# Source rows gathered into whole records and scattered from there, GpSimd's loops of the first stages written out

## The chip, the cores and the metric

The kernel runs on one core of a Trainium2 chip. The time is the device time of one execution in microseconds (us). The engines are TensorE (PE; its weight loads are shown as PEld), VectorE (DVE), ScalarE (ACT), GpSimd (POOL) and SyncE (SP). They run their own instruction streams and wait for each other on semaphores. Sixteen DMA engines move data; SP and ACT issue plain DMAs, POOL issues the indirect ones.

## What is computed

```python
# x [100000, 64] f32, src and dst [50000] int32, dst sorted
def gnn0(x, W, b, edge_index):                 # src is the target here, dst the neighbour
    tgt, src = edge_index
    edge = jnp.concatenate([x[tgt], x[src] - x[tgt]], axis=1)
    h = jax.nn.relu(edge @ W + b)
    return jnp.maximum(jax.ops.segment_max(h, tgt, num_segments=x.shape[0], ...), 0.0)

def gnn1(x, edge_index, W1, b1, W2, b2):
    row, col = edge_index
    deg = segment_sum(ones, col);  dis = deg ** -0.5 (0 where deg is 0)
    norm = dis[row] * dis[col]
    coeffs = softmax(W2 @ relu(W1 @ [x.mean(axis=0), mean, std, N, E] + b1) + b2)
    result, tx = coeffs[0] * x, x
    for k in range(1, 6):
        tx = segment_sum(norm[:, None] * tx[col], row)
        result = result + coeffs[k] * tx
    return result

edge_index = stack([src, dst])
x = layernorm(x + gnn0(x, ...))
x = layernorm(x + gnn1(x, ...))
```

The edges come ordered by `dst`, and both sums run over `src`. So the kernel first sorts the edges by `src`.

## The kernel before

Everything that the change touches is in `count_and_place`, which sorts the 50,000 edges. An edge is one lane of a tile of 128 edges; there are ET = 392 tiles, in EB = 98 batches of four. A node number is split into a high part `hi` (which of 250 rows) and a low part `lo` (which of 400 columns), and one-hot vectors of the two, multiplied on TensorE, add to a table of all nodes. The function has five parts, each a block of its own, with a barrier of all engines behind it.

**Preparing (to 24.05 us).** `ids` are loaded and transposed, DVE computes `recs` (the two node numbers of each edge), `hi`, `lo`, and `x_at`, the row of `x` that an edge needs, as an unsigned integer (L303).

**Counting (24.05 to 325 us).** 98 batches. For each, DVE writes the one-hot tiles `ohp` (L377) and `ohc` (L379, two per tile), ACT writes `far` (L409, four) and `ohd` (L414), PE multiplies them into `cps` (L454, 16 matmuls). Two slots of each tile alternate. Beside this, rows of `x` are fetched: in each batch ACT copies two columns of `x_at` into a small tile `at_x` (`fetch`, L403), POOL issues two indirect gathers from it into `rows_x` (L394), and ACT copies the two gathered rows of each lane into `edge_x` (L427). Before its next `fetch` on a slot ACT waits until the gathers of the former one have landed (`gathered`), and POOL waits for `at_ready` and `kept`. SP fills the record table `rec` with zeros, 24 pieces, one for each time that `kept[0]` goes up.

**Classifying (325 to 633 us).** 98 batches again, with the other two tiles of each batch gathered in the same way (L553, L562, L580). DVE does the most here (L491 to L524), ACT computes `dist_f` and `hiT_f`, PE looks up and adds.

**Prefix sums (633 to 674.6 us).** DVE alone, for the most part. `onesc`, a tile of ones, is an operand of the scans (L658).

**Placing (674.6 to 1339.8 us).** 98 turns, one for each batch, again with two slots. In a turn:

- SP loads `hibc` and `srcbc`, each one row of node numbers broadcast to all lanes (`rows`, L748), and, in between, carries `x` through SBUF to write it out with five more columns (`widen` loads `wide`, `widened` stores it to `x_ext`). Its order in a turn is rows, store, load, and each waits for its own semaphores: rows for `rows_used` (DVE) and `dist_done` (ACT) of its slot, the store for `wide_ready` (ACT), the load for the former store from that slot.
- DVE compares (`ranks`, L787, four), adds up the position (`pos`, L819), writes one-hot tiles (L797, L798) and picks from PE's result (`pick`, L810, four). The first needs the rows of its slot.
- ACT copies the table out of PSUM (`high`, L917), computes `dist` (L894, needs the same rows as DVE) and `hiT` (L898), copies the rest (`low`, L921), and then runs `records`: it waits until the scatters of the record slot `rec_sb` two turns ago have landed, copies the gathered row into it (L908), adds node columns to `wide` (`factor`, L903), and copies the two ids of the record (L911).
- PE does 28 matmuls (L854, L876, L883).
- POOL waits for `pos_ready` and `rec_ready` and issues four indirect scatters of 264 bytes per lane from `rec_sb` into `rec` (L976).

POOL's three loops are loops at run time, of two batches an iteration. Their waits are against values in registers that `settle` computes anew for each batch. After the placing come the edge pass, five sum passes and the results; they read `rec` and `x_ext` and are not touched.

Of the kernel before, what the change touches and what calls it, by code (L numbers as in the profile page):

```python
# [32 lines left out]
ds = bass.ds  # L33
# [42 lines left out]
D_GT = 3  # L76
LATE = 1
# [113 lines left out]
def count_and_place(nc, d, k):  # L191

    with ExitStack() as scope:
# [10 lines left out]
        edge_x = sb("edge_x", [P, EB, 4, C])  # L204
# [14 lines left out]
        x_at = sb("x_at", [P, ET + 8], U32)  # L219
# [14 lines left out]
        with (nc.sbuf_tensor("ids", [P, 2, BLK, P], I32) as ids,  # L234
# [49 lines left out]
            def _(dve):  # L284
# [4 lines left out]
                dve.memset(x_at[:, ET:], 0)  # L289
# [13 lines left out]
                dve.tensor_scalar(x_at[:, 0:ET], recs[:, 0:ET, 1], 0.0, None, ALU.max)  # L303
                link(dve.tensor_scalar(lo8[:], lo[:, 1], -3.5, 0.125, ALU.add, ALU.mult))
# [51 lines left out]
        at_ready, gathered, kept = pairs("at_ready_x", "gathered_x", "kept_x")  # L356
        with ExitStack() as inner:
# [6 lines left out]
            at = isb("at_x", [P, 2, 2], U32)  # L364
            rows_x = isb("rows_x", [P, 2, 2, C])
# [32 lines left out]

            @block.scalar
            def _(act):  # L400
                def fetch(i, s):
                    act.wait_ge(gathered[s], i * 32)
                    act.activation(at[:, s], x_at[:, ds(i * 8 + s * 4, 2)], ACT.Copy).then_inc(at_ready[s], 1)  # L403

# [11 lines left out]
                for s in range(2):  # L416
                    fetch(0, s)
# [45 lines left out]
        weighted, added_f, at_ready, gathered, kept = pairs("weighted", "added_f", "at_ready_y", "gathered_y", "kept_y")  # L463
        flags_ready, zero_ready, acted = sem("flags_ready"), sem("zero_ready_f"), sem("acted")
        with ExitStack() as inner:
# [12 lines left out]
            at = isb("at_y", [P, 2, 2], U32)  # L478
            rows_x = isb("rows_y", [P, 2, 2, C])
# [65 lines left out]
            @block.gpsimd  # L545
            def _(pool):
                with pool.Fori(0, EB // 2) as i:
                    for s in range(2):
                        again, before = settle(pool, k, i + 1, i)
                        pool.wait_ge(at_ready[s], again)  # L550
                        pool.wait_ge(kept[s], before)
                        for j in range(2):
                            pool.indirect_dma_start(  # L553
                                out=rows_x[:, s, j, :], out_offset=None, in_=d.x,
                                in_offset=bass.IndirectOffsetOnAxis(ap=at[:, s, j:j + 1], axis=0),
                            ).then_inc(gathered[s], 16)

            @block.scalar
            def _(act):
                def fetch(i, s):  # L560
# [13 lines left out]
                for s in range(2):  # L574
                    fetch(0, s)
# [1514 lines left out]
```

## Time and profile before

| | us |
|---|---|
| median of 3 runs | 3430.16 (3429.51 to 3432.37) |
| the profiled execution | 3425.73 |
| its span in the trace | 3424.0 |

| part | from, us | to, us | DVE busy | ACT busy | PE busy | POOL busy |
|---|---|---|---|---|---|---|
| counting | 24.05 | 325 | 277.4 | 286.3 | 288.1 | 189.9 |
| classifying | 325 | 633 | 304.8 | 256.4 | 175.7 | 188.2 |
| prefix sums | 633 | 674.6 | 37.7 | 2.2 | 3.2 | 0.0 |
| placing | 674.6 | 1339.8 | 575.4 | 440.5 | 520.3 | 411.3 |
| all later passes | 1339.8 | 3424 | 1378.0 | 1079.5 | 941.2 | 1400.5 |

A barrier of all engines ends each part, so a part takes as long as its slowest engine needs with its waits. The busy times tell who is a candidate for that; who it is in fact, the waits and the order of time inside the part tell.

### The profile page before, as it was taken

What the parts mean: (1) busy time and instruction counts of PE and PEld (TensorE: products, weight loads), DVE (VectorE), ACT (ScalarE), POOL (GpSimd) and SP (SyncE); (2) the same over time, 40 slices, a digit from 0 to 9 for tenths busy, and PEclk for the clock granted to TensorE, in tenths of its full rate; (3) what the DMA queues carried; (4) which work ended last, traced back from release to release, by engine and by line L of the source; (5) the groups of instructions that cost most, each with busy time, mean ns of one, the idle gap of its engine ahead of it and who ended that gap; (6) DMA issues with size and microseconds to landing.
All of it is one profiled execution on the core that took longest, in us unless ns stands there. A gap on an engine that the chain in (4) does not pass through costs nothing. (4 is left out here: it accounts for less than half of the span.)

```text
span 3424.0 us, 69227 instructions
## 1 busy us (share of the span) xinstructions
PE 1930.5 (56%) x9465; PEld 1127.7 (33%) x9465; DVE 2589.6 (76%) x12088; ACT 2065.2 (60%) x5029; POOL 2195.8 (64%) x2359
## 2 busy tenths in 40 slices
PE   6998555387778885898888997333432333000000
PEld 4776444254445442444444443111111111000000
DVE  8998999999888886778888877645656666555554
ACT  6998988367666664777777777325554600344443
POOL 5665666266666665667667666466765666677776
PEclk9999999799999997657777667555555555555555
DMA  3311445266666665677777777566766743222221
GB/s 118 116 22 37 112 104 109 52 171 185 187 178 180 184 179 123 155 179 183 185 186 184 185 183 165 155 150 167 200 179 163 198 95 77 70 72 69 72 75 53
DMA packets 736768, 467.17 MB, mean 136 GB/s; under 512 B 411287, under 2 KB 622546, under 8 KB 736728
## 3 DMA queue, kind: packets, MB, share of 16 engines
q1 hardware_dynamic: 636084, 321.23, 34.6%
q0 software_dynamic: 75296, 92.22, 13.6%
q10 hardware_dynamic: 25348, 53.33, 4.8%
q14 instruction: 34, 0.28, 0.0%
q8 instruction: 6, 0.10, 0.0%
HBM read 271.38 MB, written 197.86 MB: 137 GB/s over the span
## 5 line engine op out<-in xcount | busy, mean ns | idle before, releaser
L976 POOL DMA_INDIRECT rec<-rec_sb,pos x392 | 396.2, 1011 | 242.4 <-issue 234.9
L1686 POOL DMA_INDIRECT rows_H<-tab,at_H x424 | 408.0, 962 | 213.4 <-DVE at_H L1750 111.8
L1177 POOL DMA_INDIRECT rows_M<-x_ext,at_M x400 | 380.6, 952 | 185.8 <-issue 179.1
L1966 POOL DMA_INDIRECT out_x<-res_L,to_L x384 | 374.0, 974 | 140.1 <-issue 103.0
L1718 ACT ACTIVATE node_H<-node_H,mean,M2n 125x64 f32<-125x64 f32 x800 | 273.6, 426 | 258.0 <-issue 150.9
L1858 PE MATMUL zT_H<-ident,z_H 128*64 128x128 f32 x496 | 150.4, 407 | 444.1 <-issue 355.9
L876 PE MATMUL gps<-table,hiT 125*128 125x400 bf16 x1568 | 319.9, 350 | 85.4 <-DVE picked L810 84.3
L394 POOL DMA_INDIRECT rows_x<-in_x,at_x x196 | 189.9, 969 | 118.1 <-issue 72.3
L553 POOL DMA_INDIRECT rows_y<-in_x,at_y x196 | 188.2, 960 | 118.2 <-ACT edge_x L580 68.3
L787 DVE SCALAR_TENSOR_TENSOR eq<-srcbc,recs,mask 128x128 bf16<-128x128 f32 (+3 forms) x392 | 194.7, 551 | 71.6 <-DMA srcbc<-src_rows 71.1
L1983 ACT ACTIVATE std_L<-M_L,coef 128x2 f32<-128x2 f32 x192 | 56.8, 296 | 285.2 <-DVE M_L L2045 285.2
L613 PE MATMUL aps<-ohc_f,ohp_f 128*125 128x400 bf16 x784 | 156.6, 343 | 125.0 <-DVE ohp_f L524 125.0
L876 PEld LDWEIGHTS gps<-table,hiT 125*128 125x128 bf16 x1568 | 154.9, 102 | 217.8 <-DVE picked L810 105.4
L379 DVE TENSOR_SCALAR ohc<-iota,lo 128x400 bf16<-128x400 f16 x784 | 221.6, 323 | 0.0
L454 PE MATMUL cps<-ohc,ohp 128*125 128x400 bf16 x784 | 203.3, 341 | 10.1 <-ACT ohd L414 5.5
L1858 PEld LDWEIGHTS zT_H<-ident,z_H 128*64 128x64 f32 x496 | 45.4, 140 | 484.1 <-issue 483.5
L810 DVE SCALAR_TENSOR_TENSOR picked<-gps,ohc 128x400 bf16<-128x400 f32 x392 | 200.9, 566 | 0.4 <-issue 0.3
L454 PE MATMUL cps<-ohc,ohd 128*125 128x400 bf16 x784 | 198.0, 334 | 0.0
L1797 DVE TENSOR_TENSOR_SCAN sums_H<-cont,sums_H,zT_H 64x256 f32<-64x256 f32 (+1 forms) x248 | 182.4, 735 | 1.5 <-issue 0.5
L1190 POOL DMA_INDIRECT d_got_M<-factor,d_at_M x138 | 139.7, 1013 | 67.5 <-POOL d_at_M L1186 39.4
L894 ACT ACTIVATE dist<-hibc,part 125x512 f32<-125x512 f32 x196 | 130.3, 713 | 63.5 <-DMA srcbc<-src_rows 63.4
L409 ACT ACTIVATE far<-iota,hi 128x250 f32<-128x250 f16 x392 | 163.6, 488 | 1.1 <-issue 1.1
(327 smaller groups left out, 6207.4 us busy)
## 6 DMA issues: line engine op xcount, KB each, us to landing
tab<-given_M SPq DMA_DIRECT2D x98, 384.0 KB
hibc_f<-dst_hi_rows SPq DMA_DIRECT2D x98, 256.0 KB
hibc<-hi_rows SPq DMA_DIRECT2D x98, 256.0 KB
srcbc<-src_rows SPq DMA_DIRECT2D x98, 256.0 KB
tab<-given_M SPq DMA_DIRECT2D x98, 256.0 KB
own<-given_M SPq DMA_DIRECT2D x98, 256.0 KB
own_L<-own SPq DMA_DIRECT2D x192, 128.0 KB
x_ext<-wide SPq DMA_DIRECT2D x100, 241.5 KB
```

The source lines that it names most:

```text
L379: last = dve.tensor_scalar(ohc[:, u, j, w], k.iota[:], lo[:, w, t], None, ALU.is_equal)
L394: pool.indirect_dma_start(out=rows_x[:, s, j, :], out_offset=None, in_=d.x, in_offset=bass.IndirectOffsetOnAxis(ap=at[:, s, j:j + 1], axis=0),
L454: last = pe.matmul(cps[2 if w else j // 2][:, h, 0:NR], rows[:, u, j, h::2], ohc[:, u, j, w], start=False, stop=True, skip_group_check=True)
L787: last = dve.scalar_tensor_tensor(eq[:, j, 0:n], srcbc[:, s, 0:n], recs[:, t, 1], mask[:, GPOS - n:GPOS], ALU.is_equal, ALU.mult, accum_ou ...
L810: dve.scalar_tensor_tensor(picked[:, j], gps[j][:, 0:NR], 1.0, ohc[:, s, j], ALU.mult, ALU.mult, accum_out=at[:, s, j:j + 1]).then_inc(got ...
L876: last = pe.matmul(gps[j][:, 0:NR], hiT[:, s, h, j * P:(j + 1) * P], table[:, s, w, h], start=h + w == 0, stop=h + w == 2)
L976: pool.indirect_dma_start(out=d.rec, out_offset=bass.IndirectOffsetOnAxis(ap=pos[:, s, j:j + 1], axis=0), in_=rec[:, s, j, :], in_offset=N ...
L1177: pool.indirect_dma_start(out=rows[:, s, j, :], out_offset=None, in_=d.x_ext, in_offset=bass.IndirectOffsetOnAxis(ap=at[:, s, j:j + 1], ax ...
L1686: pool.indirect_dma_start(out=rows[:, s, j, :], out_offset=None, in_=gather, in_offset=bass.IndirectOffsetOnAxis(ap=at[:, s, j:j + 1], axi ...
L1718: last = act.activation(node[:, s, j], node[:, s, j], ACT.Identity, scale=k.M2n[:, col], bias=k.mean2[:, col])
L1858: last = pe.transpose(zT[s][:, j * P:(j + 1) * P], z[:, s, j, :], k.ident[:])
L1966: pool.indirect_dma_start(out=d.out, out_offset=bass.IndirectOffsetOnAxis(ap=to[:, s, j:j + 1], axis=0), in_=res[:, s, j, :], in_offset=No ...
```

## The change

- `edge_x` gets 66 columns instead of 64. It now holds whole records: the row of `x` and, behind it, the two ids, which DVE copies there once, in the preparing part.
- POOL gathers straight from columns of `x_at` into `edge_x`. `at_x`, `rows_x`, ACT's `fetch` and its copy into `edge_x` go, in counting and in classifying, and so do their semaphores. One new semaphore counts the landings; it is waited for at the end of each part only.
- The gathers are no longer two in each batch of both parts. 220 are issued in counting, one after the other, and 172 in classifying.
- POOL's three loops are written out, and the waits of the third are against constants.
- In placing, `records` goes from ACT but for its `factor`; `rec_sb` and `rec_ready` go. POOL scatters from `edge_x` once `pos` is ready.
- SP's fill of `rec` waits for `dst_ready[0]` instead of `kept[0]`. The scans take their ones from `kind[:, 3]` instead of `onesc`.

```diff
@@ preparing, DVE
                 dve.tensor_scalar(x_at[:, 0:ET], recs[:, 0:ET, 1], 0.0, None, ALU.max)
+                dve.tensor_copy(edge_x[:, :, :, C:EXT].rearrange("p b j w -> p (b j) w"), recs[:, 0:ET, :])
@@ counting, POOL (classifying alike, with range(GATHERS, ET) and ET * 16)
-                with pool.Fori(0, EB // 2) as i:
-                    for s in range(2):
-                        again, before = settle(pool, k, i + 1, i)
-                        pool.wait_ge(at_ready[s], again)
-                        pool.wait_ge(kept[s], before)
-                        for j in range(2):
-                            pool.indirect_dma_start(
-                                out=rows_x[:, s, j, :], out_offset=None, in_=d.x,
-                                in_offset=bass.IndirectOffsetOnAxis(ap=at[:, s, j:j + 1], axis=0),
-                            ).then_inc(gathered[s], 16)
+                for t in range(GATHERS):
+                    pool.indirect_dma_start(
+                        out=edge_x[:, t // 4, t % 4, 0:C], out_offset=None, in_=d.x,
+                        in_offset=bass.IndirectOffsetOnAxis(ap=x_at[:, t:t + 1], axis=0),
+                    ).then_inc(x_gathered, 16)
+                pool.wait_ge(x_gathered, GATHERS * 16)
@@ counting, ACT (classifying alike)
-                for s in range(2):
-                    fetch(0, s)
...
                         dst_rows(i, s)
-                        fetch(i + 1, s)
-                        act.activation(edge_x[:, ds(i * 2 + s, 1), 0:2].rearrange("p a j c -> p (a j) c"), rows_x[:, s],
-                                       ACT.Copy).then_inc(kept[s], 1)
@@ counting, SP
-                    sp.wait_ge(kept[0], done)
+                    sp.wait_ge(dst_ready[0], done)
@@ placing, ACT
-                def records(i, s):
-                    act.wait_ge(scattered[s], i * 64)
-                    act.activation(rec[:, s, :, 0:C], edge_x[:, ds(i + s * (EB // 2), 1)]
-                                   .rearrange("p a j c -> p (a j) c"), ACT.Copy)
-                    factor(i, s)
-                    act.activation(rec[:, s, :, C:EXT], recs[:, ds(i * 4 + s * (ET // 2), 4), :], ACT.Copy
-                                   ).then_inc(rec_ready[s], 1)
...
-                        records(i, s)
+                        factor(i, s)
@@ placing, POOL
-                with pool.Fori(0, EB // 2) as i:
+                for i in range(EB // 2):
                     for s in range(2):
-                        again, = settle(pool, k, i + 1)
-                        pool.wait_ge(pos_ready[s], again)
-                        pool.wait_ge(rec_ready[s], again)
+                        pool.wait_ge(pos_ready[s], i + 1)
                         for j in range(4):
                             pool.indirect_dma_start(
                                 out=d.rec, out_offset=bass.IndirectOffsetOnAxis(ap=pos[:, s, j:j + 1], axis=0),
-                                in_=rec[:, s, j, :], in_offset=None, bounds_check=REC - 1, oob_is_err=False,
+                                in_=edge_x[:, i + s * (EB // 2), j, :], in_offset=None, bounds_check=REC - 1, oob_is_err=False,
                             ).then_inc(scattered[s], 16)
```

The order on POOL in counting and classifying, before (a branch back ends each loop):

```order
L388 UNCONDITIONAL_BRANCH
L388 ISA
L394 DMA rows_x<-in_x,at_x 128x64 x4
L388 REGISTER_ALU
L388 COMPARE_AND_BRANCH
L357 UNCONDITIONAL_BRANCH
L545 UNCONDITIONAL_BRANCH
L547 UNCONDITIONAL_BRANCH
L547 ISA
L553 DMA rows_y<-in_x,at_y 128x64 x4
L547 REGISTER_ALU
L547 COMPARE_AND_BRANCH
```

The same place now:

```order
L385 UNCONDITIONAL_BRANCH
L388 DMA edge_x<-in_x,x_at 128x64 x220
L358 UNCONDITIONAL_BRANCH
L529 UNCONDITIONAL_BRANCH
L532 DMA edge_x<-in_x,x_at 128x64 x172
L451 UNCONDITIONAL_BRANCH
```

The loops and their registers are gone, 392 gathers stand in two rows, split 220 to 172.

The order on ACT inside the loop of the placing, before, from the end of `low` to the next `high`, with the semaphores waited for:

```order
L921 ACTIVATE table<-tps 125x800 [waits low_left1]
L907 REGISTER_ALU
L908 ISA [waits scattered0]
L908 ACTIVATE rec_sb<-edge_x 128x4x64
L903 ISA [waits nd_ready,wide_in0]
L903 ACTIVATE wide<-nd_all 125x8x4
L911 ISA
L911 ACTIVATE rec_sb<-recs 128x4x2
L917 ACTIVATE table<-tps 125x800 [waits added0]
```

The same place now (L873 is `factor`, L883 `low`, L879 `high`):

```order
L868 ACTIVATE hiT<-dist 125x1024 [waits added1,dist_done1]
L883 ACTIVATE table<-tps 125x800 [waits low_left1]
L873 ISA [waits nd_ready,wide_in0]
L873 ACTIVATE wide<-nd_all 125x8x4
L879 ACTIVATE table<-tps 125x800 [waits added0]
```

The wait for the scatters and the two copies into `rec_sb` are gone, and `factor` stands right behind `low`.

## Rows read from the trace of the kernel before

**Rows 1.** Windows: stretch, its length, busy us of each engine (instructions), granted clock, DMA share.

```profile
24.05:325.00 300.95, 288.10 (x1574) 210.99 (x1574) 277.41 (x1180) 286.32 (x689) 189.94 (x196) 1.00 0.25 74
674.60:1339.80 665.20, 520.26 (x2754) 318.37 (x2754) 575.37 (x2552) 440.48 (x789) 411.32 (x414) 0.94 0.64 178
```

**Rows 2.** Timeline of one batch of counting: start, length, engine, line, operation.

```profile
153.62 0.19 ACT L403 ACTIVATE at_x<-x_at 128x2 uint32 x1
...
153.92 1.67 ACT L409 ACTIVATE far<-iota,hi 128x250 f32<-128x250 f16 x4
...
154.65 0.28 DVE L377 TENSOR_SCALAR ohp<-iota,hi 128x250 bf16<-128x250 f16 x1
...
155.31 0.49 DVE L377 TENSOR_SCALAR ohp<-iota,hi 128x250 bf16<-128x250 f16 x1
...
156.06 0.28 DVE L377 TENSOR_SCALAR ohp<-iota,hi 128x250 bf16<-128x250 f16 x1
...
156.56 0.19 ACT L403 ACTIVATE at_x<-x_at 128x2 uint32 x1
```

**Rows 3.** Timeline of preparing and of the start of counting.

```profile
7.24 0.69 DVE L291 CAST id_rows<-ids 128x1024 f32<-128x1024 int32 x1 [3.87 <-DMA ids<-in_dst]
...
23.71 1.28 ACT L403 ACT_TABLE_LOAD   x1 [23.71 <-PEq L238]
...
34.88 0.50 DVE L377 TENSOR_SCALAR ohp<-iota,hi 128x250 bf16<-128x250 f16 x1 [5.44 <-PE cps L454]
```

**Rows 4.** Timeline of POOL at the start of the edge pass, eleven gathers on end.

```profile
1345.61 0.96 POOL L1177 DMA_INDIRECT rows_M<-x_ext,at_M  x1 [0.30 <-issue]
...
1358.13 0.95 POOL L1177 DMA_INDIRECT rows_M<-x_ext,at_M  x1 [0.30 <-issue]
```

**Rows 5.** Timeline at the end of counting.

```profile
322.48 3.04 DVE L384 COPY cnt<-cps 125x800 f32<-125x800 f32 x3 [2.95 <-PEq L459]
```

**Rows 6.** One line of classifying: count, ns min/median/max, first and last start.

```profile
L502 DVE TENSOR_TENSOR chosen<-fps,ohq x98: 346/352/367, 332.9 to 631.9; 128x200 f32<-128x200 f32 x98
```

**Rows 7.** Waits from 700 to 1325 us: waiter, what it waited for, us, times, longest.

```profile
ACT rec_sb L908 <- DMA rec<-rec_sb,pos: 116.4, 54, 4.3
...
DVE eq L787 <- DMA srcbc<-src_rows: 71.1, 38, 2.9
...
ACT wide L903 <- DMA wide<-in_x: 13.9, 24, 0.9
```

**Rows 8.** One line of placing: count, ns min/median/max, first and last start.

```profile
L819 DVE TENSOR_TENSOR pos<-at,base x98: 148/155/162, 695.1 to 1323.7; 128x4 uint32<-128x4 f32 x98
```

**Rows 9.** Timeline of two turns of placing.

```profile
901.31 0.15 DVE L819 TENSOR_TENSOR pos<-at,base 128x4 uint32<-128x4 f32 x1
...
902.31 1.05 POOL L976 DMA_INDIRECT rec<-rec_sb,pos  x1 [0.76 <-issue]
...
904.85 0.22 ACT L903 ACTIVATE wide<-nd_all 125x32 f32 x1
...
905.27 0.92 SPq L129 DMA_DIRECT2D x_ext<-wide  x2
...
906.51 0.98 SPq L129 DMA_DIRECT2D wide<-in_x  x2
...
907.05 0.15 DVE L819 TENSOR_TENSOR pos<-at,base 128x4 uint32<-128x4 f32 x1
...
908.04 1.05 POOL L976 DMA_INDIRECT rec<-rec_sb,pos  x1 [0.76 <-issue]
908.09 0.35 SPq L748 DMA_DIRECT2D hibc<-hi_rows  x1
...
912.78 1.33 ACT L894 ACTIVATE dist<-hibc,part 125x512 f32<-125x512 f32 x2 [1.19 <-DMA srcbc<-src_rows]
...
912.93 0.35 DVE L787 SCALAR_TENSOR_TENSOR eq<-srcbc,recs,mask 128x128 bf16<-128x128 f32 x1 [1.98 <-DMA srcbc<-src_rows]
...
915.93 0.42 ACT L908 ACTIVATE rec_sb<-edge_x 128x256 f32 x1
```

More of the change, by code:

```diff
@@ L76 @@
 D_GT = 3
+GATHERS = 220
 LATE = 1
@@ L203, in count_and_place @@
         part = sb("part", [P, 2])
-        edge_x = sb("edge_x", [P, EB, 4, C])
+        edge_x = sb("edge_x", [P, EB, 4, EXT])
         x_pad = sb("x_pad", [1, EXTW])
@@ L218, in count_and_place @@
         cnt = sb("cnt", [NP, 3, NC])
-        x_at = sb("x_at", [P, ET + 8], U32)
+        x_at = sb("x_at", [P, ET], U32)
         lo8, power = sb("lo8", [P, BLK * P]), sb("power", [P, BLK * P])
@@ L355, in count_and_place @@
         pairs = lambda *names: [[sem(f"{nm}{s}") for s in range(2)] for nm in names]
-        at_ready, gathered, kept = pairs("at_ready_x", "gathered_x", "kept_x")
+        x_gathered = sem("x_gathered")
         with ExitStack() as inner:
@@ L363, in count_and_place @@
             zero = isb("zero", [P, BANK], BF16)
-            at = isb("at_x", [P, 2, 2], U32)
-            rows_x = isb("rows_x", [P, 2, 2, C])
             cps = [inner.enter_context(nc.psum_tensor(f"cps{w}", [NP, 2, BANK], FP32)) for w in range(3)]
@@ L546, in _ @@
             def _(pool):
-                with pool.Fori(0, EB // 2) as i:
[L548 to L556, printed above, removed]
+                for t in range(GATHERS, ET):
+                    pool.indirect_dma_start(
+                        out=edge_x[:, t // 4, t % 4, 0:C], out_offset=None, in_=d.x,
+                        in_offset=bass.IndirectOffsetOnAxis(ap=x_at[:, t:t + 1], axis=0),
+                    ).then_inc(x_gathered, 16)
+                pool.wait_ge(x_gathered, ET * 16)
             @block.scalar
             def _(act):
-                def fetch(i, s):
-                    act.wait_ge(gathered[s], i * 32)
-                    act.activation(at[:, s], x_at[:, ds(i * 8 + s * 4 + 2, 2)], ACT.Copy).then_inc(at_ready[s], 1)
                 def rows(i, s):
@@ L572, in rows @@
                     act.activation(hiT[:, s], dist[:], ACT.Relu, bias=1.0, scale=-1.0).then_inc(hiT_ready[s], 1)
-                for s in range(2):
-                    fetch(0, s)
                 with act.Fori(0, EB // 2) as i:
@@ L578, in _ @@
                         rows(i, s)
-                        fetch(i + 1, s)
-                        act.activation(edge_x[:, ds(i * 2 + s, 1), 2:4].rearrange("p a j c -> p (a j) c"), rows_x[:, s],
-                                       ACT.Copy).then_inc(kept[s], 1)
             @block.sync
@@ L635, in count_and_place @@
             cum, part1 = isb("cum", [NP, 4, NC]), isb("part1", [NP, 4, NC])
-            kind, onesc = isb("kind", [NP, 4, NC]), isb("onesc", [NP, NC])
+            kind = isb("kind", [NP, 4, NC])
             near = start[:, 1]
@@ L646, in _ @@
                 dve.tensor_scalar(k.D[:], hd, 1e-12, None, ALU.max).then_inc(pref_in, 1)
-                dve.memset(onesc[:], 1.0)
+                dve.memset(kind[:, 3], 1.0)
                 link(dve.tensor_scalar(inn[:], hd, 0.0, None, ALU.is_gt))
@@ L698, in count_and_place @@
         got, got_read = [sem(f"got{j}") for j in range(4)], [sem(f"got_read{j}") for j in range(4)]
-        rec_ready, scattered, based = two("rec_ready"), two("scattered"), two("based")
+        scattered, based = two("scattered"), two("based")
         seeded, high_ready, low_left = sem("seeded"), two("high_ready"), two("low_left")
@@ L718, in count_and_place @@
             pos = isb("pos", [P, 2, 4], U32)
-            rec = isb("rec_sb", [P, 2, 4, EXT])
             wide = isb("wide", [NP, 2, KN, EXTW])
@@ L937, in _ @@
                 low(1, LAST)
-                records(LAST, 0)
+                factor(LAST, 0)
                 high(0, LAST + 1)
-                records(LAST, 1)
+                factor(LAST, 1)
                 for s in range(2):
```

11 lines of the change are left out of this document (2 added, 9 removed).

## The prediction

> **What bounds the kernel now.** I read the windows by part first [rows 1]. Each part ends at a barrier, so each is judged by itself. In counting ACT and PE are both busy for about 95% of 300.95 us, DVE for 92%, and POOL, whose work is changed most, for 63%. In placing no engine is near its limit: DVE 575.4 of 665.2 us, POOL 411.3. There somebody waits, and the question is for whom.
>
> Counting, by the order of time inside one batch [rows 2]. ACT's period is 156.56 - 153.62 = 2.94 us, and it never rests: 0.30 us go to `at_x` and the copy into `edge_x` (153.62 to 153.92), and 2.64 to `far` and `ohd`. DVE's four tiles start 0.66 us apart, but 0.75 where a gather falls on them (155.31 to 156.06). So ACT sets the pace, with its fetching.
>
> Placing, by the waits [rows 7]. ACT waits 116.4 us for scatters to land before it may write `rec_sb` again, and DVE waits 71.1 us, in 38 turns, for `srcbc`. The timeline [rows 9] joins the two. ACT's `factor` stands behind the wait for the scatters; SP waits for `factor` to store `wide` (905.27), then loads `wide` (906.51), then the rows (908.09), which land at 912.8. DVE, through with its turn at 910.9, stands for 1.98 us. DVE's turn without such a wait is 907.05 - 901.31 = 5.74 us, and POOL's turn of four scatters is also 908.04 - 902.31 = 5.73. The 98 `pos` of DVE [rows 8] lie 628.6 us apart from first to last. The last two turns lack the compares and take 4.2 us each; 95 turns of 5.73 and two of 4.2 are 552.8 us. The excess is 75.8 us, of which the 71.1 are the waits for `srcbc`.
>
> **The change part by part.** *Preparing.* DVE's one copy of 784 numbers per lane into `edge_x` lies on DVE's chain. The nearest row is the cast of 1024 numbers in 0.69 us [rows 3]. In proportion that is 0.53; at half its rate, since the target is strided, it is 1.06. I take 0.85: it is strided. Cost **+0.85**.
>
> *Counting.* ACT loses 0.30 us a batch and is left with 2.64. PE needs 16 matmuls a batch; its 288.1 busy us overstate it, since its work overlaps, and by the same period of 2.94 us that it shares with ACT it can be no slower than 2.94 and, without ACT's wait, is near 16 x 0.17 = 2.7 (an estimate from the batch time less its pauses). DVE needs 4 x 0.66 and 0.09 for every gather that meets it, of which there are now 220 / 98 = 2.2 a batch: 2.64 + 0.2 = 2.84. So **DVE is late next**, at 2.84, and the gain is 0.10 a batch. But the start gains too: now DVE's third batch begins at 34.88 [rows 3], 287.6 us before the copy at 322.48 that ends the part [rows 5]. With 96 batches of 2.83 from there (271.7) and 1.1 us for PE's last matmuls the copy stands at 307.7, so 14.8 earlier. Two things come off. ACT's table load of 1.28 us [rows 3] ran beside its DMA issues and now stands behind them, in front of the first `far`: +1.0. And some of DVE's waits for PE will be left: +0.7. Gain **-13.1**.
>
> Who covers this? POOL must have its 220 gathers done. Eleven gathers written out in a row [rows 4] start (1358.13 - 1345.61) / 10 = 1.25 us apart. From 24.9 us, 220 of them end at 300.4, and with 3 us for the landing at 303, against 308 for the copy behind which only 3 us of DVE work stand. The cover is 5 to 8 us, thin. The waits of SP's fill move with ACT's batches as before: nothing.
>
> A rule of the Trainium skill speaks against packing the gathers closer. Between them DVE now has no pause. The page "SBUF — State Buffer", section "SBUF: two separate sides", has it that DVE in a two-port mode and GpSimd hold their common port exclusively, so that GpSimd can't write the descriptors of an indirect DMA until the DVE instruction ends. What the trace shows of it is small: DVE's interval is 0.09 longer beside a gather, and in counting gathers of 0.95 us are the rule even between DVE instructions on end. What it would do at worst is among the rivals.
>
> *Classifying.* DVE is the bound: its 98 batches start 332.9 to 631.9 [rows 6], 3.08 us each, nearly all of it work. ACT's copies stood beside it. There are 172 gathers instead of 196, ending after 172 x 1.25 = 215 us, and some hitches of a few tenths at the start may go: **-1**, between -4 and +3.
>
> *Placing.* ACT loses the wait for the scatters and both copies of the record; POOL loses the wait for `rec_ready` and its gap of 0.76 us [rows 9], which becomes the 0.30 of [rows 4]: 5.73 - 0.46 = 5.27 a turn, now under DVE's 5.73. The landing of a turn's scatters is only waited for by DVE's `pos` two turns later, 11.5 us on, for which 5.3 and some 3 us to land are enough. SP's work is a chain of its own. From `factor` (904.85) to the store is 0.42, to the load of `wide` 1.24 more. That load must land for the next `factor`. It takes less than 4 us where ACT waits for it (24 short waits, 13.9 us in all [rows 7]), so the loop has 5.2 to 5.6 us, less than 5.73. The other loop goes over two turns: rows land (912.78), ACT computes until 915.93, where `factor` will now stand at once: 3.15; to the store 0.42, to the load 1.24, to the rows 1.58 (906.51 to 908.09), and 4.69 until they have landed (908.09 to 912.78). The sum is 11.08, or 5.54 a turn. DVE needs 5.73. So **DVE becomes the bound** with 0.2 us a turn to spare against the rows and 0.1 to 0.5 against `wide`. With so little room a few late landings will still be felt; I leave 3 us of the 75.8: **-72.8**. Behind the last `pos` SP's chain of `wide` runs on for 16 us to the barrier at 1339.8; without the wait for scatters it starts a little earlier: -0.6.
>
> *Prefix sums and later passes*: the same instructions, 0. They start earlier and nothing in them waits for a clock on the wall.
>
> **Sum** against the profiled execution: 3425.7 + 0.85 - 13.1 - 1 - 72.8 - 0.6 = 3339.1. The median of the runs shown is 4.4 us above the profiled one, so the forecast of the median is 3343.5, say 3344, or 2.5% less.
>
> **The rivals.** *A, the rows still come late.* The two-turn loop has 0.38 us of room in 11.46. The DMA engines are 0.64 busy over placing [rows 1] and would be 0.72. If the landing takes 1 us longer for it, the loop is 12.1, or 6.05 a turn, and 95 x 0.3 = +29 us: 3373. For it: the same bytes in less time. Against it: today's rows land in 4.7 us right beside stores and scatters.
>
> *B, POOL ends counting.* Each gather may have to wait for the running DVE instruction, whose length is 0.28 [rows 2]. Then it takes 1.53: 24.9 + 220 x 1.53 + 3 = 364 us, where the part would have ended its work near 310: +54, 3398. Against it: the gathers between busy DVE instructions today. (The rule of the page above would have it so.)
>
> *C, slower than before: the written-out code.* POOL now runs nearly 800 indirect DMAs in straight line where three short loops stood. If the stream of instructions can't be brought in as fast, each costs x more. Counting then loses 220x less about 7 us of cover, placing 392x less 0.46 x 98 = 45 (classifying has cover enough). The gain of 86.7 is gone at 612x = 86.7 + 52, so from x = 0.23 us on. At x = 0.3 it is 3344 + 184 - 52 = 3476. Against it: the eleven gathers at 0.30 us gaps, which are straight-line code; for it, that they are only eleven.
>
> *D, the rows were never late for the scatters' sake*, or POOL's backlog stays: only counting gains, some 12 us, 3417. Against it is the order in [rows 9]. If counting, too, is held by POOL, within 0.2% of 3430.
>
> *E, a little more*: DVE also sheds waits in classifying and loses none in placing, 3330.
>
> **How the numbers follow.** The forecast gets 0.63 (its own range 3334 to 3356, from the bounds of the copy, of classifying and of the stalls left), A 0.17, B 0.05, C 0.05, D 0.05 (0.03 for the gain in counting alone, 0.02 for none), E 0.05. The range takes in the forecast, A with another 10 us, and E's upper half: 3332 to 3385. A measurement of this kernel tells 0.2% (7 us) from no change. Faster: 0.63 + 0.17 + 0.05 + 0.03 + 0.05 = 0.93; same 0.02; slower 0.05.
>
> **What would show it.** In counting, the `ohp` tiles of DVE without a pause, a batch in 2.8 us, the copy of `cnt` at about 310; POOL's gathers 1.25 us apart with a short wait at the end. In placing, no wait of ACT for scatters, `pos` 5.73 us apart in nearly all turns, little or no wait for `srcbc`, POOL's gaps at 0.30 within a turn and a wait for `pos` between turns; the part in about 592 us. Wrong would be: waits of DVE for `srcbc` of over 10 us in all (A), gathers of over 1.3 us (B), gaps on POOL of over 0.5 us inside a turn (C), or another length of the passes behind the placing.

## The result and the profile after

| | before | after |
|---|---|---|
| median, us | 3430.5 (3427.9 to 3440.1) | 3405.1 (3397.1 to 3417.0) |
| profiled execution | 3425.7 | 3406.7 |
| its span | 3424.0 | 3404.7 |

The ratio is 0.9922, with an interval of 0.9908 to 0.9937. The kernel is faster by 25 us, where 87 had been forecast, and 3405 lies outside the range of 3332 to 3385.

The windows of the changed kernel, cut at its own barriers. Columns as in [rows 1].

```profile
24.54:361.70 337.16, 280.15 (x1574) 214.88 (x1574) 277.25 (x1180) 324.27 (x539) 217.16 (x220) 1.00 0.24 69
361.70:713.40 351.70, 178.13 (x1574) 137.00 (x1575) 344.74 (x1414) 236.51 (x297) 164.63 (x173) 0.93 0.36 89
713.40:1315.00 601.60, 489.80 (x2754) 310.59 (x2754) 583.08 (x2552) 394.05 (x593) 426.53 (x415) 0.98 0.72 197
```

| part | before, us | after, us | change | forecast |
|---|---|---|---|---|
| preparing | 24.05 | 24.54 | +0.5 | +0.85 |
| counting | 300.95 | 337.16 | **+36.2** | -13.1 |
| classifying and prefix sums | 349.6 | 351.7 | +2.1 | -1 |
| placing | 665.2 | 601.6 | **-63.6** | -73.4 |
| later passes | 2084.2 | 2089.7 | +5.5 | 0 |

The changes add up to -19.3, which is 3404.7 - 3424.0. The two cuts at the end of counting do not lie quite alike: 325.00 is 0.5 us ahead of the end of the copy of `cnt` (322.48 + 3.04 = 325.52 [rows 5]), 361.70 just behind it (358.59 + 3.04 = 361.63). So about 0.6 us of the +36.2 belongs to the row below it. Most of the miss, 49 us, is in counting, which became longer. There ACT was to lose 0.3 us a batch, and its busy time went up instead, from 286.3 [rows 1] to 324.3 us, though it has 150 instructions fewer. The timeline of ACT in counting shows what came in:

```profile
151.33 1.67 ACT L400 ACTIVATE far<-iota,hi 128x250 f32<-128x250 f16 x4
153.03 1.04 ACT L405 ACTIVATE ohd<-far 128x1000 bf16<-128x1000 f32 x1
154.08 1.28 ACT L400 ACT_TABLE_LOAD   x1
155.38 1.69 ACT L400 ACTIVATE far<-iota,hi 128x250 f32<-128x250 f16 x4
157.10 1.04 ACT L405 ACTIVATE ohd<-far 128x1000 bf16<-128x1000 f32 x1
158.04 1.67 ACT L400 ACTIVATE far<-iota,hi 128x250 f32<-128x250 f16 x4
```

Two batches take 158.04 - 151.33 = 6.71 us, with a table load in every second one. The lines of `far` and of the table load in the changed kernel (count, ns min/median/max, first and last start), and the waits of counting:

```profile
L400 ACT ACT_TABLE_LOAD  x49: 1283/1283/1283, 26.6 to 348.7; - x49
L400 ACT ACTIVATE far<-iota,hi x392: 485/488/506, 27.9 to 353.8; 128x250 f32<-128x250 f16 x196
```

```profile
DVE ohp L376 <- PE cps L440: 54.0, 46, 6.3
PE cps L440 <- ACT ohd L405: 53.7, 47, 3.9
```

From 27.9 to 353.8 are 97.75 batches, so 3.33 us each, where DVE was to set 2.83. PE waits 53.7 us for ACT's `ohd`, and DVE 54.0 us for PE to free its tiles, 46 times: about once in each of the 49 iterations of two batches. Such a wait is what a load in the loop would leave; e1 tests it. Before, the table load stood once, ahead of the loop [rows 3], and the loop had none. In both kernels the load, which the kernel's code does not name, stands in front of the first activation of the part. That had been `fetch(0, s)`, which stood ahead of the loop and went with the rest of the fetching. The first activation left is `far`, inside the loop, and the load stands there. The order of the changed kernel on ACT shows it (the row before the loop's body is its branch):

```order
L410 DMA tab<-zeros 128x1728
L410 DMA own<-zeros 128x1152
L412 UNCONDITIONAL_BRANCH
L400 ISA
L400 ACT_TABLE_LOAD
L400 ACTIVATE far<-iota,hi 128x250
```

The Trainium skill, in "ScalarE: Activation LUTs", section "What ACT_TABLE_LOAD costs", has some 1283 ns for the load and 1380 ns of draining for a switch to another set. The trace agrees on the first (1.28 us); a switch to another set isn't the case here, and `far` starts 1.30 us after the start of the load. The Trainium skill, in "ScalarE activation tables: per-element evaluation and per-set limits", section "Table sets in the compiler and the runtime", says that the back end places the loads per block. The trace of the changed kernel agrees, with the load in the block of the loop's body; where a load stood ahead of the loop (before and e1), the body has none.

In placing the forecast mechanism is there. The waits from 733 to 1299 us, and the line of `pos`, which answers to [rows 8]:

```profile
ACT wide L873 <- DMA wide<-in_x: 9.5, 18, 2.2
...
ACT dist L864 <- DMA srcbc<-src_rows: 1.0, 3, 0.4
DVE pos L789 <- DMA rec<-edge_x,pos: 0.4, 1, 0.4
```

```profile
L789 DVE TENSOR_TENSOR pos<-at,base x98: 146/151/201, 733.9 to 1299.1; 128x4 uint32<-128x4 f32 x98
```

DVE's 71.1 us for `srcbc` and ACT's 116.4 us for scatters [rows 7] are gone, and the DMA engines' share rose from 0.64 to 0.72 without making the rows late. The positions lie 565.2 us apart instead of 628.6.

### The profile page after: what moved, and what is told of

Its sections match the earlier page's. It is cut to its first block and busy times, and to the rows that moved or that the text cites. A ratio compares the mean times of both kernels' runs of the same rounds, so it can differ in the third digit from the quotient of the medians.

```text
span 3404.7 us, 67218 instructions
## 1 busy us (share of the span) xinstructions
PE 1901.5 (56%) x9465; PEld 1130.4 (33%) x9465; DVE 2600.0 (76%) x12088; ACT 2033.9 (60%) x4485; POOL 2214.5 (65%) x2359
## 5 line engine op out<-in xcount | busy, mean ns | idle before, releaser
L936 POOL DMA_INDIRECT rec<-edge_x,pos x392 | 411.3, 1049 | 163.8 <-issue 159.7
L1818 PE MATMUL zT_H<-ident,z_H 128*64 128x128 f32 x496 | 150.4, 407 | 444.4 <-issue 349.6
L846 PE MATMUL gps<-table,hiT 125*128 125x400 bf16 x1568 | 300.2, 335 | 91.9 <-DVE picked L780 90.8
L388 POOL DMA_INDIRECT edge_x<-in_x,x_at x220 | 217.2, 987 | 85.9 <-issue 69.8
L532 POOL DMA_INDIRECT edge_x<-in_x,x_at x172 | 164.6, 957 | 106.0 <-issue 55.2
L440 PE MATMUL cps<-ohc,ohp 128*125 128x400 bf16 x784 | 200.6, 338 | 53.7 <-ACT ohd L405 53.7
L846 PEld LDWEIGHTS gps<-table,hiT 125*128 125x128 bf16 x1568 | 146.1, 98 | 222.5 <-DVE picked L780 125.2
L879 ACT ACTIVATE table<-tps 125x800 bf16<-125x800 f32 x99 | 82.9, 837 | 168.1 <-PE tps L853 168.1
L1403 DVE TENSOR_TENSOR_SCAN sums_M<-cont,sums_M,pT_M 64x512 f32<-64x512 f32 (+1 forms) x98 | 123.4, 1259 | 58.2 <-PE pT_M L1235 58.0
```

The lines of the kernel that those rows point to most:

```text
L388: pool.indirect_dma_start(out=edge_x[:, t // 4, t % 4, 0:C], out_offset=None, in_=d.x, in_offset=bass.IndirectOffsetOnAxis(ap=x_at[:, t:t ...
L440: last = pe.matmul(cps[2 if w else j // 2][:, h, 0:NR], rows[:, u, j, h::2], ohc[:, u, j, w], start=False, stop=True, skip_group_check=True)
L846: last = pe.matmul(gps[j][:, 0:NR], hiT[:, s, h, j * P:(j + 1) * P], table[:, s, w, h], start=h + w == 0, stop=h + w == 2)
L936: pool.indirect_dma_start(out=d.rec, out_offset=bass.IndirectOffsetOnAxis(ap=pos[:, s, j:j + 1], axis=0), in_=edge_x[:, i + s * (EB // 2), ...
L1818: last = pe.transpose(zT[s][:, j * P:(j + 1) * P], z[:, s, j, :], k.ident[:])
```

## The experiments

Of the kernels below, e1 to e4 ran beside a kernel before of 3433.0 us, e5 and e6 beside one of 3433.8, e8 and e9 beside one of 3428.7. They are compared by their ratios. e7 is a single execution, and only its placing part is read.

**e1, the table load ahead of the loop.** The changed kernel with one activation on a scratch tile:

```diff
+                act.activation(warm[:], k.iota[:, 0:1], ACT.Copy)
                 act.wait_ge(init, 3)
                 act.dma_start(d.x_ext[N:N + 1, :], x_pad[:]).then_inc(fills, 16)
```

> The changed kernel with one more instruction: ACT copies one column into a scratch tile ahead of its loop in counting, so that its table load stands there once. Theory T (the changed kernel's counting is long because the table load, 1.28 us, now stands inside ACT's loop and runs 49 times): no load in the loop, a batch of counting at 2.84 us instead of 3.37, the copy of cnt at about 309 instead of 358.6, the whole near 3406 - 49 = 3357 us. Rival G (counting is long because POOL's gathers now stand close together and hold up DVE): the loads go, but a batch stays above 3.2 us and the time within 10 us of 3405. Placing stays at 601 us in both.

Measured: 3374.5 us, ratio 0.9834 [0.9820, 0.9847]; the changed kernel had 0.9922. The cause that was expected is shown, the 3357 us are missed by 17. The line of `far` in e1, and DVE at the end of its counting part:

```profile
L401 ACT ACTIVATE far<-iota,hi x392: 486/488/503, 26.8 to 291.0; 128x250 f32<-128x250 f16 x196
```

```profile
296.98 3.04 DVE L384 COPY cnt<-cps 125x800 f32<-125x800 f32 x3 [2.50 <-PEq L447]
333.23 0.27 DVE L514 MEMSET zero_f<- 128x256 uint32 x1 [33.21 <-PEq L358]
```

A batch takes (291.0 - 26.8) / 97.75 = 2.70 us. The copy of `cnt` comes at 296.98, 61.6 us sooner than in the changed kernel:

```profile
358.59 3.04 DVE L383 COPY cnt<-cps 125x800 f32<-125x800 f32 x3 [3.80 <-PEq L445]
```

That is even 12.4 before the forecast 309.4 (the prediction's 307.7 and the 1.7 that it adds for the load and for waits). But the part does not end there. DVE stands idle for 33.2 us until the barrier, and the time gained is 31. POOL's rows in e1 say for whom it waits, its gathers and then the instructions at the block's end:

```profile
L389 POOL DMA_INDIRECT edge_x<-in_x,x_at x220: 947/1053/1472, 25.0 to 321.4; - x110
```

```profile
L358 DVEq DRAIN  x1: 24/24/24, 300.3 to 300.3; - x1
...
L358 POOLq DRAIN  x1: 8788/8788/8788, 324.1 to 324.1; - x1
```

The gathers start (321.4 - 25.0) / 219 = 1.35 us apart, not 1.25: beside the one-hot tiles of DVE one takes 1.05 us (the median), and 0.95 once DVE is through, from 301 us on. It is not DVE's work as such: in the classifying part of the changed kernel, where DVE is busy for 344.74 of 351.70 us, the median gather takes 0.95 too. The last lands at 324, and then POOL's DRAIN takes 8.8 us, to 332.9. In the changed kernel both were hidden behind ACT, with the drain from 313.6 to 322.4. In the kernel before, the drain was there as well, and in its trace:

```profile
L357 POOLq DRAIN  x1: 8752/8752/8752, 315.0 to 315.0; - x1
```

It ended at 323.8 there, 2 us ahead of DVE's.

**e2, placing alone.** The kernel before with the whole records in `edge_x` and the changed placing part; gathers through `rows_x` and ACT's copies stay in the first parts.

```diff
-        edge_x = sb("edge_x", [P, EB, 4, C])
+        edge_x = sb("edge_x", [P, EB, 4, EXT])
+                dve.tensor_copy(edge_x[:, :, :, C:EXT].rearrange("p b j w -> p (b j) w"), recs[:, 0:ET, :])
...
-                        records(i, s)
+                        factor(i, s)
```

> The kernel before with the placing part of the change alone: whole records in the SBUF array, scatters straight from it, written out; gathers in counting and classifying as before, through ACT. If placing gives the whole gain and counting the whole loss, this is 3430 - 63 = 3367 us, with counting at 300.9 us (no table load in its loop) and placing at about 601. If the placing needs the other parts of the change too, it stays above 3380.

Measured: 3363.3 us, 0.9794 [0.9779, 0.9809]. This half of the change alone is better than the whole. The line of `pos` in e2:

```profile
L819 DVE TENSOR_TENSOR pos<-at,base x98: 148/152/227, 696.0 to 1261.4; 128x4 uint32<-128x4 f32 x98
```

565.4 us again, so placing's gain does not rest on anything in the earlier parts.

**e3, counting and classifying alone**, with the table load ahead: straight gathers as in the change, placing as before, with its copies, ACT's wait and POOL's loop.

```diff
-                        factor(i, s)
+                        records(i, s)
...
-                for i in range(EB // 2):
+                with pool.Fori(0, EB // 2) as i:
...
-                                in_=edge_x[:, i + s * (EB // 2), j, :], in_offset=None
+                                in_=rec[:, s, j, :], in_offset=None
```

> The gathers of the changed kernel (220 and 172, straight into the array, written out) with the table load ahead of the loop, and the placing of the kernel before: wait for the scatters, two copies on ACT, loop on POOL. Theory T: counting gains 12 to 14 us, placing stays at 665: 3416 to 3420 us. Rival G: counting longer than before, over 3440 us.

Measured: 3440.9 us, 1.0020 [1.0010, 1.0030]. Even with the load repaired, this half costs a little. The number is that of the rival, the cause is not: the gathers hardly held up DVE. Its counting computes faster (the copy of `cnt` at 297.1 instead of 322.5) and ends later, since the barrier comes at 333 instead of 326, from POOL's gathers and drain.

**e4, only the copies kept.** As e1, but ACT's wait and its two copies into `rec_sb` stay, and POOL's scatters are written out as in the change.

```diff
-                        factor(i, s)
+                        records(i, s)
...
                         pool.wait_ge(pos_ready[s], i + 1)
+                        pool.wait_ge(rec_ready[s], i + 1)
```

> As the one with the table load ahead of the loop, but ACT's wait for the scatters and its two copies into rec_sb kept in placing; POOL's loop written out. It parts the two halves of the placing's gain. If POOL's gap of 0.76 us between batches was what held ACT and so SP and DVE (a POOL turn of 5.2 instead of 5.73 lets the scatters land in time), placing is near 605 us and the whole within 10 us of the one without copies. If the wait itself must go, placing stays over 640 us.

Measured: 3443.9 us, 1.0036 [1.0023, 1.0050]. The waits in its placing part:

```profile
ACT rec_sb L881 <- DMA rec<-rec_sb,pos: 115.4, 57, 4.3
...
DVE eq L760 <- DMA srcbc<-src_rows: 59.4, 37, 2.5
```

Both waits of [rows 7] are back, at 115.4 and 59.4 us against 116.4 and 71.1, with POOL's code in straight line, and the `pos` lie 630.9 us apart from first to last. Between e1 and e4 only the record's copies and ACT's wait differ, and the whole gain of placing with them (and the wait for `rec_ready`, which they bring). How much the wait is worth and how much the copies' own time was not parted.

Writing out POOL's scatter loop gave nothing by itself. It even cost something, which e3 and e4 show, since they differ in that loop alone. A turn of each in which DVE waits for no rows, from `pos` to `pos`, with POOL's first scatter and the fourth `ohc`, first in e3 (a loop at run time), then in e4 (written out):

```profile
908.06 0.15 DVE L792 TENSOR_TENSOR pos<-at,base 128x4 uint32<-128x4 f32 x1
...
909.06 1.05 POOL L949 DMA_INDIRECT rec<-rec_sb,pos  x1 [3.35 <-issue]
...
909.62 0.31 DVE L771 TENSOR_SCALAR ohc<-iota,lo 128x400 bf16<-128x400 f16 x1
909.85 0.15 DVE L775 TENSOR_TENSOR base<-rank,pen 128x4 f32<-128x4 f32 x1
...
913.79 0.15 DVE L792 TENSOR_TENSOR pos<-at,base 128x4 uint32<-128x4 f32 x1
```

```profile
905.66 0.16 DVE L792 TENSOR_TENSOR pos<-at,base 128x4 uint32<-128x4 f32 x1
...
906.61 0.97 POOL L948 DMA_INDIRECT rec<-rec_sb,pos  x1 [3.40 <-DVE pos L792]
...
907.22 0.45 DVE L771 TENSOR_SCALAR ohc<-iota,lo 128x400 bf16<-128x400 f16 x1
907.59 0.14 DVE L775 TENSOR_TENSOR base<-rank,pen 128x4 f32<-128x4 f32 x1
...
911.53 0.15 DVE L792 TENSOR_TENSOR pos<-at,base 128x4 uint32<-128x4 f32 x1
```

With the loop the turn is 5.73 us, and the first scatter starts 1.00 us behind `pos`. Written out it starts 0.95 behind, the fourth `ohc` takes 0.37 from its start to the next instead of 0.23, and the turn is 5.87. Turns of 5.73 are the rule among those without a wait in both kernels with the loop (46 of 95 before, 44 in e3), turns of 5.86 to 5.87 in those without it (49 in e4, 81 in the changed kernel). Why 0.05 us of earlier start should do this is open. A scatter straight from `edge_x` in a loop at run time was not tried.

**e6, 184 gathers in counting instead of 220**, load ahead:

```diff
-GATHERS = 220
+GATHERS = 184
```

> The kernel with ScalarE's table load ahead of its counting loop, and 184 instead of 220 of the 392 row gathers in the counting part (208 instead of 172 in the classifying part). Theory: with the load out of the loop, GpSimd ends the counting part, by 220 gathers at 1.35 us from 25 us on, their landing, and the 8.8 us of the drain that closes its block: 333.2 us, while DVE, PE and ScalarE are done at 297 and the copy of cnt at 300.5. With 184 gathers GpSimd's end is 25 + 184 x 1.35 + 3 + 8.8 = about 285 us, so the copy of cnt ends the part at 300 to 301: 32 us less than 333.2. In the classifying part 208 x 1.28 + 8.8 = 275 us is still under the 308 us of that part, so it stays as long. Placing stays at 602 us. Median 3374.5 - 32 = 3342 us. Rival: the 1.35 us is no time of GpSimd's but of the DMA engines or of DVE, and the part ends elsewhere, or the classifying part grows by the 36 gathers x 1.28 = 46 us because GpSimd ends it: then the median stays at about 3375 or above.

Measured: 3346.0 us, 0.9747 [0.9722, 0.9772], where 3342 were expected. DVE and the drain in e6:

```profile
297.34 3.04 DVE L384 COPY cnt<-cps 125x800 f32<-125x800 f32 x3 [2.50 <-PEq L447]
301.02 0.27 DVE L514 MEMSET zero_f<- 128x256 uint32 x1 [0.64 <-PEq L358]
```

```profile
L358 POOLq DRAIN  x1: 5848/5848/5848, 276.4 to 276.4; - x1
...
L453 POOLq DRAIN  x1: 7805/7805/7805, 569.1 to 569.1; - x1
```

The 33.2 us of DVE's idle time became 0.64, and the barrier moved from 333 to 300.8, the 32 us that were expected. POOL is done at 282.2. The drain took 5.8 us instead of 8.8, which was not expected. The second line above is the one at the end of e6's classifying part, behind 208 gathers, and this is that of the changed kernel, behind 172:

```profile
L451 POOLq DRAIN  x1: 4865/4865/4865, 586.2 to 586.2; - x1
```

So behind gathers that are written out the drain takes 4.87 us for 172, 5.85 for 184, 7.81 for 208 and 8.79 for 220: on one line, 0.082 us more for each gather. It is thus a part of what a gather costs. The 8.75 behind the 196 of the kernel before, which are in a loop, and the 4.64 behind the 392 scatters of the changed kernel are not on that line. What sets the length is open.

**e9, the same 184 with the load left in the loop.**

```diff
 (the changed kernel)
-GATHERS = 220
+GATHERS = 184
```

> The changed kernel with 184 instead of 220 gathers in the counting part, ScalarE's table load left in its loop. Theory: in the changed kernel ScalarE alone ends the counting part, at 358.6 us, and GpSimd with its drain is done at about 322, so 36 gathers fewer change nothing: 3405 us. Only with the load out of the loop does the number of gathers decide (3374.5 with 220, 3346 with 184). Rival: part of the 36 us that the counting part is longer comes from the dense gathers; then the part ends sooner with 184 of them, by up to 10 us.

Measured: 3409.0 us, 0.9938 [0.9923, 0.9953], beside the changed kernel's 0.9922; the intervals overlap. DVE's copy of `cnt` has the very row that it has in the changed kernel, from 358.59 on. With the load in the loop the gathers are covered; POOL's limit only counts once the load is out. The two causes stand one behind the other: ACT at 358.6, POOL at 333, then DVE at 297.

**e7, no scatters**: e6 without POOL's 392 scatters and without DVE's wait for them ahead of `pos`. This leaves the record table as it was filled, so only the placing part says anything.

> The same kernel with 184 gathers, and all 392 scatters left out, so that the table of records stays as it was filled and what the later passes compute from it is not the reference's. Only the placing part is read. Theory: without GpSimd's scatters DVE's turn is 5.73 us, the fourth one-hot tile 0.23, and the part 13 us shorter than 602: 589. Rival: the 0.14 us belongs to DVE's own stream, to the write of the positions or to the loop: then the turn stays at 5.86 and the part at 600 to 602.

The whole took 3855 us, nearly all of the excess in the later passes, which then read a table of blanks. For the placing part, two `pos` of DVE and the fourth `ohc` between them, first of e7 (where `pos` is L790), then of e6:

```profile
902.22 0.29 DVE L790 TENSOR_TENSOR pos<-at,base 128x4 uint32<-128x4 f32 x1
...
903.77 0.46 DVE L770 TENSOR_SCALAR ohc<-iota,lo 128x400 bf16<-128x400 f16 x1
904.00 0.30 DVE L774 TENSOR_TENSOR base<-rank,pen 128x4 f32<-128x4 f32 x1
...
907.94 0.31 DVE L790 TENSOR_TENSOR pos<-at,base 128x4 uint32<-128x4 f32 x1
```

```profile
902.66 0.16 DVE L791 TENSOR_TENSOR pos<-at,base 128x4 uint32<-128x4 f32 x1
...
903.62 0.97 POOL L938 DMA_INDIRECT rec<-edge_x,pos  x1 [0.71 <-issue]
...
904.23 0.45 DVE L770 TENSOR_SCALAR ohc<-iota,lo 128x400 bf16<-128x400 f16 x1
904.60 0.14 DVE L774 TENSOR_TENSOR base<-rank,pen 128x4 f32<-128x4 f32 x1
...
908.53 0.15 DVE L791 TENSOR_TENSOR pos<-at,base 128x4 uint32<-128x4 f32 x1
```

Without scatters a turn is 907.94 - 902.22 = 5.72 us; with them 908.53 - 902.66 = 5.87. The difference lies in the fourth `ohc`: from its start to that of `base` it is 0.23 in e7 and 0.37 in e6. Over the part the first and last `pos` are 550.8 us apart (673.2 to 1224.0) instead of 564.6 (674.2 to 1238.8), 13.8 less where 13 were expected. So the scatters, as they are issued here, cost DVE 0.14 us a turn. The first of them starts at 903.62, beside the third `ohp`, and ends at 904.59, as the stretched `ohc` does. The kernel before and e3 have as many scatters, the first also beside the third `ohp` (902.31 [rows 9], 909.06 above), and a turn of 5.73. So it is not the scatters alone that cost the 0.14, but how they fall once their loop is written out. Read the rows by their starts: the durations of DVE are recorded some 0.15 us longer in e7 (0.29 for `pos` instead of 0.16), where the work goes faster.

**e5, the positions behind the one-hot tiles** (from e6), so that a batch's scatters start elsewhere:

```diff
-                        positions(i + s - 1, 1 - s)
                     hots(i + s, 1 - s)
+                    if not first:
+                        positions(i + s - 1, 1 - s)
+                    bases(i + s, 1 - s)
                     pick(i, s)
```

(`bases` is the sum that gives `base`, until now the end of `hots`. The wait for the former picks, until now in `positions`, stands ahead of `hots`.)

> The same kernel with 184 gathers, and in the placing part DVE's sum that gives the positions issued after the eight one-hot tiles instead of ahead of them, so that GpSimd's scatters of a batch start when DVE is past those tiles. In the changed kernel the fourth one-hot tile of a turn takes 0.37 us instead of 0.23, and the turn 5.86 us instead of the 5.73 that was forecast. Theory: GpSimd's first scatter, which starts in that tile, holds DVE for 0.14 us; wherever it starts it costs about as much, unless it falls on an instruction with a wait for another engine. Then the tile is back at 0.23, a pick or an eq takes the 0.14 instead, and the placing part stays at 598 to 604 us. Rival: the 0.14 us lies in the one-hot tile alone (its half-width output at full speed is what a scatter disturbs, a pick or an eq at one element a cycle is not): then the turn is 5.73, 97 turns x 0.14 = 13 us less, and the part takes 588 us.

Measured: 3363.0 us, 0.9795 [0.9767, 0.9823], slower than e6. Four rows of DVE in e5:

```profile
900.30 0.32 DVE L770 TENSOR_SCALAR ohc<-iota,lo 128x400 bf16<-128x400 f16 x1
900.53 0.15 DVE L793 TENSOR_TENSOR pos<-at,base 128x4 uint32<-128x4 f32 x1
900.88 0.16 DVE L776 TENSOR_TENSOR base<-rank,pen 128x4 f32<-128x4 f32 x1 [0.19 <-DVE pos L793]
...
906.60 0.16 DVE L793 TENSOR_TENSOR pos<-at,base 128x4 uint32<-128x4 f32 x1
```

The turn is 6.07 us. The last tile is short again (0.23 from its start to that of `pos`), but `base` now waits for the `pos` right ahead of it: 0.35 us from start to start instead of 0.07. Neither expectation had this, and the experiment did not separate them.

**e8, the same with `base` behind the picks**, so that this wait goes:

```diff
-                    bases(i + s, 1 - s)
                     pick(i, s)
+                    bases(i + s, 1 - s)
```

> The kernel with ScalarE's table load ahead of the loop and 184 gathers in the counting part, the positions issued behind the one-hot tiles, and the sum that gives base behind the four picks, so that no instruction waits for the positions just written (with base right behind them it waited 0.19 us a batch, and the turn was 6.07 us). Theory, from the turns measured so far: 5.73 us without scatters; 5.86 with the first scatter in the fourth one-hot tile; and with the positions behind the tiles 6.07, of which 0.28 + 0.07 are the wait at base and its step, and nothing is left for the scatter: so the turn is 5.73 to 5.75, the placing part 589 to 591 us instead of 602, and the median 12 us under that of the same kernel with the old order (3346), 3334 us. Rival: the scatter takes its 0.14 us from a pick instead, or GpSimd, which now starts a batch some 1.9 us later, gets no further than before: the turn stays at 5.86 and the median at 3346; or the wait comes back elsewhere, and the median is 3350 to 3363.

Measured: 3342.3 us, 0.9750 [0.9736, 0.9764], against 0.9747 of e6: the time does not tell them apart. In the trace:

```profile
902.47 0.38 DVE L770 TENSOR_SCALAR ohc<-iota,lo 128x400 bf16<-128x400 f16 x1
902.77 0.27 DVE L769 TENSOR_SCALAR ohp<-iota,hi 128x250 bf16<-128x250 f16 x1
...
903.62 0.15 DVE L793 TENSOR_TENSOR pos<-at,base 128x4 uint32<-128x4 f32 x1
...
909.41 0.15 DVE L793 TENSOR_TENSOR pos<-at,base 128x4 uint32<-128x4 f32 x1
```

A turn is 5.79 us, and 0.07 of the scatters' cost is left, in the second `ohc` (0.30 from its start to the next). Half the 0.14 went by moving the scatters, not all. The 12 us were too much to expect: the expectation took 0.28 and 0.07 off the 6.07 of e5, but the 0.07 is the step of `base`, which the 5.73 holds already. With 0.28 alone off, e5 gives 5.79, as measured here; the first and last `pos` are 559.3 us apart, 5.3 less than in e6, and the median shows nothing certain of it.

## Why the prediction was wrong, step by step

The profiled execution was forecast at 3339.1 and was 3406.7, so 67.6 us are to be found.

- **Counting, +49.3** (0.6 of it by the cuts named above). The step that failed is "ACT's table load of 1.28 us ... now stands behind them, in front of the first `far`: +1.0". It stands in front of the first `far` of the loop's body, and runs 49 times. At 1.30 us each that is 64 us of ACT, which has next to no pause to hide it: its 2.64 us of work stand against a batch of 2.70. e1 took it out and DVE's side ended 61.6 us sooner; less the 12.4 by which that is ahead of the forecast, this is the miss. The sentence had the right instruction and the right place and missed that the place repeats. The rows of the new order, quoted above, show it.
- **Counting's cover** ("5 to 8 us, thin") was wrong as well, but hidden by the first error. Two terms of it failed. A gather takes 1.35 us beside a DVE without pauses, not 1.25: 22 us over 220. And the end was taken as the landing plus nothing, where the drain of 8.8 us stood in the trace of before. With both, POOL's end is 333 and not 303. Rival B had this mechanism, at 1.53 a gather; the measured 1.35 is about a third of the way there. The Trainium skill's rule ("SBUF — State Buffer", section "SBUF: two separate sides"), by which one of DVE and GpSimd blocks the other while it holds the common port, has the direction right in e1's counting: 0.95 us a gather with DVE idle, 1.05 beside its one-hot tiles. Those 0.10 us are the whole rise of the interval from 1.25 to 1.35; in classifying, beside a busy DVE, the median gather shows nothing of it.
- **The pace without the load** came out better than forecast, 2.70 a batch and not 2.83 (e1). The gathers were charged 0.09 on DVE for each of 2.2; little of that is seen.
- **Placing, +9.8.** The mechanism was right in each of its links: ACT's wait gone, `factor` earlier, rows in time, DVE the bound. e4 shows that the copies and the wait were the cause, e2 that nothing else is needed. The term that was mis-sized is DVE's turn: 5.86 and not 5.73, taken over from a kernel whose scatters were in a loop. Without scatters it is 5.72 (e7), and with the loop 5.73 (before, e3); with the scatters written out it is 5.87 even where all else in placing is as before (e4). So it is the writing-out, part of the change and reckoned a gain of 0.46 us a turn on POOL, that cost DVE 0.13 to 0.14. Over 97 turns that is some 12.6 us, less the 3 us that were kept for late rows and not needed: about 9.6.
- **Classifying and prefix sums, +3.1.** Forecast -1, measured +2.1. From the barrier to the first `pos` it is 369.2 us before, 371.9 after, 369.7 in e2 with the old gathers, 373.4 in e6 with 36 gathers more than after, and 374.7 in e9, which differs from the changed kernel in that number alone. That order goes with the dense gathers beside DVE. But e7, with as many as e6, has 372.0, so a difference of 1 to 2 us is within what the profiled executions vary, and the cause is not shown.
- **Preparing, -0.4**: the copy cost 0.5, as its length in proportion had it, not half-rate.
- **Later passes, +5.5.** The same instructions took 2078 us in e1 and 2093 in e3. So this is within the variation from one execution to another, and nothing shows an effect of the change.

The sum: 49.3 + 9.8 + 3.1 - 0.4 + 5.5 = 67.3.

Rival A didn't happen: DVE waits for rows nowhere. Rival C didn't: POOL's gap between written-out gathers and scatters is 0.30 us. Single gaps of up to 3.3 us occur, one in each part of gathers and three inside turns of scatters; the loops of the kernel before have such gaps too (2.2 us in counting, up to 3.2 in placing). They are too few to matter, and their cause is open. What the written-out code did cost lay elsewhere, in DVE's turn. Rival D's number (3417) is nearest to the result, and for the opposite reason: placing gained and counting lost.

What the change was worth without its slip is e6: 3346 us, 2.5% less than before, which is what had been forecast, by other shares: counting some 25 us shorter (the copy of `cnt` ends at 300.38 instead of 325.52), placing 64 (`pos` from first to last). That agreement in total is partly luck, and needed two edits that the change didn't have.

## What to carry to other kernels

Before an instruction at the head of a stream is called useless, ask what else it did: here a small copy ahead of a loop was also the place where ScalarE's table was loaded, and without it the load moved into the loop. Look through the new order for one-time work (table loads, register set-up) between a loop's branch and its back-branch, and multiply by the count. And when a part ends at a barrier, work out the end of every engine to its drain, since an engine with slack in busy time (POOL, 63% here) can be the next to end last. A duration read off a loop, like DVE's 5.73 us here, holds for that order of code: when another engine's loop beside it is written out, it has to be read anew.

## What the runs showed of the hardware that was not expected

- An ACT_TABLE_LOAD inside a loop runs in every iteration, though no other table was loaded in between: 49 times 1.28 us.
- POOL's DRAIN at the end of a block with indirect DMAs took 8.8 us (after, e1), 8.75 (before) and 5.8 (e6), after the landing of the last had been waited for. Behind 172 to 220 written-out gathers it grew by 0.082 us with each, and in e7, where the placing block has no indirect DMA, it took 0.05 us. It ends the block if nothing else does (e1).
- Indirect DMAs and DVE can slow each other a little: a gather took 1.05 us instead of 0.95 beside the one-hot tiles of e1's counting, and a turn of four written-out scatters cost DVE 0.14 us (e6 against e7), 0.07 with the positions behind the tiles (e8), and next to nothing in a loop at run time (5.73 in before and e3, against 5.72 without scatters).
- With `base` right behind `pos`, DVE's wait for its own result cost 0.28 us (e5).
